# Weighted one-hot of an edge tile: two engines and a four-tile mask, or four tensor_scalar operations on VectorE

### What is the reference?

```python
xn = _layernorm(x)                                    # 6250 nodes x 256
msgs = edge_weight[:, None] * xn[dst]                 # 100,000 edges
gnn = segment_sum(msgs, src, num_segments=6250)       # sorted into tiles by the kernel
x = x + gnn + mix(xn)                                 # mix: linear attention with second moments, 8 heads of 32
x = x + moe_ffn(_layernorm(x))                        # 16 experts, the best 2 of each token
```

### What was edited?

VectorE makes the one-hot of each tile in one tensor_scalar: it compares the column numbers with the tile's places (one scalar for each partition) and multiplies by the tile's weights (a second). ScalarE's activations for it, and the semaphore between the two engines, are gone. ScalarE's query code is otherwise in the same order.

```diff
-            def offsets(q):
-
-                if 4 * q < 2 * EP:
-                    if 4 * q >= 2 * EB:
-                        act.wait_ge(s_pair, ORDER["edge", 2 * q - EB + 1] + 1)
-                    act.wait_ge(s_recs, NRB)
-                    for t in range(4 * q, 4 * q + 4):
-                        act.activation(wd[t % (2 * EB)], iotaP, ACT.Square, scale=-1.0, bias=locA[:, t:t + 1]).then_inc(s_off, 1)
...
             def key_turn(s):
                 k = s % 2
-                if s >= SKIP:
-                    offsets(2 * (s - SKIP) + 2)
                 act.wait_ge(s_bias, s + 2)
...
                     evac_xT(s + 1, 1 - k)
-                if s >= SKIP:
-                    offsets(2 * (s - SKIP) + 3)
                 act.wait_ge(s_kd, s + 1)
...
-                ahead(0)
-                features(0)
-                ahead(1)
-                features(1)
-                ahead(2)
-                features(2)
-                ahead(3)
-                if z < 2 * NQB - 1:
-                    turn_q(z + 1)
-                ahead(4)
-                features(3)
-                for i in range(5, len(mine)):
-                    ahead(i)
+                for g in range(4):
+                    if g == 3 and z < 2 * NQB - 1:
+                        turn_q(z + 1)
+                    features(g)
...
             def weights(q):
 
                 if 4 * q < 2 * EP:
-                    mine = wdA[:, 4 * q % (2 * EB):4 * q % (2 * EB) + 4, :]
-                    v.wait_ge(s_off, 4 * (q + 1))
-                    v.scalar_tensor_tensor(out=mine, in0=mine, scalar=0.0,
-                                           in1=wA[:, 4 * q:4 * q + 4].unsqueeze(2).broadcast_to([P, 4, P]),
-                                           op0=ALU.is_equal, op1=ALU.mult).then_inc(s_d, 1)
+                    for t in range(4 * q, 4 * q + 4):
+                        a = v.tensor_scalar(wd[t % (2 * EB)], iotaP, locA[:, t:t + 1], wA[:, t:t + 1], ALU.is_equal, ALU.mult)
+                    a.then_inc(s_d, 1)
```

More of the change, by code:

```diff
@@ L479, in program @@
         s_add = sem("s_add")
-        s_off = sem("s_off")
         s_etab = sem("s_etab")
@@ L962, in _ @@
             for s in range(NK):
-                if s == SKIP:
-                    offsets(0)
-                    offsets(1)
                 key_turn(s)
[L967 to L970, removed]
             def turn_q(z):
@@ L984, in query_half @@
                 n = P * width(z // 2)
-                mine = [e // 2 + 2 for e in range(first_edge(z), first_edge(z + 1)) if e % 2 == 0]
                 def features(g):
@@ L993, in features @@
                         act.activation(feat[g % 2][h][:, 0:n], bank[h][:, 0:n], ACT.Square).then_inc(s_feat, 1)
-                def ahead(i):
-                    for q in mine[i:i + 1]:
-                        offsets(q)
-                ahead(0)
-                features(0)
-                ahead(1)
-                features(1)
-                ahead(2)
-                features(2)
-                ahead(3)
-                if z < 2 * NQB - 1:
-                    turn_q(z + 1)
-                ahead(4)
-                features(3)
-                for i in range(5, len(mine)):
-                    ahead(i)
+                for g in range(4):
+                    if g == 3 and z < 2 * NQB - 1:
+                        turn_q(z + 1)
+                    features(g)
             turn_q(0)
```

### What does the profiler show before the change?

One profiled execution on the slowest core, in us unless ns is written; L12 is line 12 of the kernel. 1 busy time (PEld: TensorE's weight loads), 2 busy tenths in 40 slices (PEclk: granted clock), 3 DMA queues, 4 the chain that ended last, 5 costly groups with the idle time before them and its releaser, 6 DMA issues.

```text
span 2324.9 us, 43084 instructions
## 1 busy us (share of the span) xinstructions
PE 1867.5 (80%) x11890; PEld 1256.7 (54%) x11938; DVE 1524.7 (66%) x3822; ACT 1092.2 (47%) x3069; POOL 1360.3 (59%) x1265
## 2 busy tenths in 40 slices
PE   4657676788988888799999999996748999999930
PEld 2435453455555455445455545545637888888820
DVE  5999998888888888755555555665653333333348
ACT  3736562333333333355666566653623444444433
POOL 1164344777777777677777777772773555333333
PEclk9769887899999999999999999996559999999975
DMA  8411011233333333233433343386764555555573
GB/s 293 142 41 34 25 29 25 78 89 87 88 92 89 89 89 89 81 104 113 121 113 113 112 121 113 112 97 142 245 199 80 93 95 94 94 93 93 94 233 136
DMA packets 160920, 248.21 MB, mean 107 GB/s; under 512 B 26161, under 2 KB 122803, under 8 KB 160756
## 3 DMA queue, kind: packets, MB, share of 16 engines
q0 software_dynamic: 64496, 144.32, 26.5%
q1 hardware_dynamic: 93300, 99.37, 14.0%
q10 hardware_dynamic: 2960, 2.57, 0.4%
HBM read 182.25 MB, written 63.91 MB: 106 GB/s over the span
## 4 chain that ended last, share of the span: by engine, by line
PE 39%; POOL 6%; issue 5%; DVE 4%; DMA 2%; ACT 2%; DVEq 0%; SPq 0%; POOLq 0%; ACTq 0%
PE bqk L2119 9%; PE bank L2099 9%; PE b L1850 6%; PE bank L1975 3%; PE bqk L1986 3%; POOL big L795 3%; POOL z_dram L804 3%; PE b L1864 2%; DMA big<-xn_dram,big 1%; PE b L2089 1%; DVE big L1636 1%; PE b L1852 1%; PE bqk L1994 1%; PE bqk L1993 1%; DVE st L1160 1%
## 5 line engine op out<-in xcount | busy, mean ns | idle before, releaser
L795 POOL DMA_INDIRECT big<-xn_dram,big x832 | 852.9, 1025 | 298.3 <-issue 220.5
L1850 PE MATMUL b<-big 128*128 128x256 f32 x1468 | 395.8, 395 | 10.5 <-DVE acc L1402 4.7
L1850 PEld LDWEIGHTS b<-big 128*128 128x128 f32 x1468 | 262.7, 193 | 174.0 <-DVE acc L1402 77.4
L824 POOL DMA_INDIRECT sum_dram<-mid,idxy x113 | 175.4, 1552 | 276.8 <-ACT mid L1067 209.0
L1402 DVE TENSOR_TENSOR acc<-acc,b 128x256 f32 x465 | 193.5, 416 | 211.3 <-PE b L1850 163.0
L935 ACT ACTIVATE big<-big 128x128 f32<-128x128 f32 x832 | 265.5, 403 | 34.3 <-PE b L1850 16.5
L2119 PE MATMUL bqk<-big,mid 128*128 x896 | 220.9, 389 | 29.4 <-issue 28.0
L2099 PEld LDWEIGHTS bank<-late,mid 128*128 128x128 f32 x1808 | 221.6, 193 | 5.7
L2099 PE MATMUL bank<-late,mid 128*128 128x128 f32 x1808 | 222.0, 276 | 0.0
L1725 DVE TENSOR_TENSOR mid<-bqk,mid 128x256 f32<-128x256 f32 x112 | 47.5, 425 | 242.5 <-PE bqk L2119 242.5
L2119 PEld LDWEIGHTS bqk<-big,mid 128*128 128x128 f32 x896 | 161.0, 189 | 66.4 <-issue 48.3
(11 more groups left out here) (336 smaller groups left out, 3491.9 us busy)
## 6 DMA issues: line engine op xcount, KB each, us to landing
big<-w SPq DMA_DIRECT2D x32, 512.0 KB
mid<-z_dram SPq DMA_DIRECT2D x114, 130.0 KB, 2.1
mid<-b SPq DMA_DIRECT2D x113, 128.0 KB, 3.3
big<-xn_dram,big POOLq DMA_INDIRECT x832
sum_dram<-mid SPq DMA_DIRECT2D x19, 640.0 KB, 11.0
big<-sum_dram SPq DMA_DIRECT2D x18, 640.0 KB, 8.9
acc<-x_pad SPq DMA_DIRECT2D x10, 640.0 KB, 6.5
xn_dram<-big SPq DMA_DIRECT2D x9, 640.0 KB, 3.3
```

Source lines behind the costliest of these rows:

```text
L795: pool.indirect_dma_start(out=gx[t % GB], out_offset=None, in_=xn_dram, in_offset=bass.IndirectOffsetOnAxis(ap=dstA[:, t:t + 1], axis=0)). ...
L824: pool.indirect_dma_start(out=sum_dram[t % 2], in_=yo[t % 4], in_offset=None, out_offset=bass.IndirectOffsetOnAxis(ap=idxy[t % 4][:, 0:1], ...
L1850: a = pe.matmul(ps_pair[p % 2][:, 0:C], wd[t % (2 * EB)], gx[t % GB], start=(j == 0), stop=(j == 1))
```

### How fast was the old version?

| | before |
|---|---|
| measured, median of three | 2326.84 us |
| the profiled execution's own time | 2326.72 us |
| its span in the profile | 2324.9 us |
| PE busy | 1867.5 us (80%) |
| DVE busy | 1524.7 us (66%) |
| ACT busy | 1092.2 us (47%) |
| POOL busy | 1360.3 us (59%) |

### What happened to the run time?

About level: a run takes 0.34% more time than it did.

The kernel after the change took 2335.29 us (median of 11 runs, 2330.21 to 2338.01), beside 2326.7 us for the kernel before (12 runs): a ratio of 1.0034, 95% interval 1.0025 to 1.0043. It is slower by about 8 us. The profiled execution took 2335.19 us, with a span of 2333.4 us against 2324.9.

The account below looks back on a forecast made before the run. The prediction took VectorE's packed stretch to bound the key turns and TensorE the query stage. It summed 2326.8 + 14 (key turns) - 4 (given back) to about 2337 us, range 2318 to 2354.

Parts of the forecast that it names:

- One quad on the path, the other free: In each key turn, VectorE work added to one of two quads lengthens the path; the other, made while VectorE waits, is free.
- The price of four operations: Packed quad of a key turn: four small operations take 0.86 to 1.13 us against 0.61; 14 us taken over 45 turns.
- half slope: VectorE tensor_scalar: time per column is half the 1.03 ns a column of a tensor_tensor.
- fixed part: VectorE operations: 155 ns for each operation, whatever its number of columns.
- What the query stage gives back: Query halves: TensorE sets the pace, busy 49.82 of 50 us; 4 us given back for waits at transitions and the end.
- The way to a faster kernel: Scalar reading hides behind the operation before; ScalarE's freed time gains TensorE some 10 us: 2317 us; faster given 0.25.
- Slower gathers as a third cause: Small operations slow GpSimd's gathers, busy 38.11 of 50 us, adding to the slower side; no size or own chance given.

### Why was the prediction right, and which of its sizes were off?

**The main cause.** The change makes the kernel slower because one of the two quads of one-hots in each key turn is made in a stretch where VectorE has no idle time and TensorE waits for its last product. The four tensor_scalars hold VectorE 1.03 us there against 0.65, and a key turn grows from 11.88 to 12.25 us: 17.2 us over the stage. With that one quad alone put back, the kernel took 2313.4 us, 0.49% less than the kernel before, and the key stage was 525.6 us, to the tenth as before; the rest is what the query stage gives back. With the same operations and that quad moved to where VectorE waits, it took 2303.1 us, 0.88% less than before.

**The outcome.** Forecast were 2337 us and slower; measured 2335.3 us, 0.34% slower. The mechanism was right, and that the number is this close is partly luck: the loss in the key turns and the gain in the query stage were both taken too small, by 3.2 and by 6.1 us, and 1.4 us lie in stages that the forecast left out.

**One quad on the path, the other free: right.** The first quad takes 1.05 us from its start to VectorE's next operation before the change and after it, since VectorE had been waiting for ScalarE's squares. With this quad alone put back the kernel took 2336.1 us, 0.50% above the kernel before (0.33 to 0.68%), so nothing came back.

**The price of four operations: right in kind, the value taken from its range too low.** The forecast built one operation from a half slope, a fixed part and 68 ns for each scalar, gave 0.25 to 0.5 us for a quad and took 14 us for 45 turns, 0.31 us a turn. Measured: 0.38 us for the quad, 0.37 for the turn, 17.2 us for the stage. Its model was better than the value that it took: it gives 221 ns for an operation without scalars, 289 with one and up to 357 with two, and the median durations are 221, 283 and 340 ns. The scalars are the cause. The operations start 257 ns apart with two scalars, 196 with one and 136 with none; with none, the stage took 525.3 us and its loss was gone. The half slope holds too: after a tensor_tensor of 128 columns the next operation starts 202 ns later, 66 ns more than the 136, and half of the slope of 1.03 ns a column (from 508 ns for 343 columns and some 0.68 us for 512) makes an estimated 66 ns over 128 columns. The Trainium skill, "VectorE: DVE Perf Modes", section "The perf-mode tier table (the rule you actually need)", gives fp32 tensor_scalar in SBUF 2x and tensor_tensor 1x; these numbers agree.

**What the query stage gives back: mis-sized.** The forecast gave back 4 us, as it saw TensorE full there (49.82 of 50 us) and ScalarE and VectorE at ease. In the two traces the query stage got shorter by 10.1 us, 4.6 over the first 21 of 25 intervals and 5.5 over the last four. With the query stage alone in the new way the kernel was 0.32% (0.21 to 0.43%) faster than before, some 7 us. The step that failed was to read a full TensorE in the middle of the stage as the state of all of it. At both ends TensorE waited for gathered rows: 11.4 us before the change, 2.1 after it, and 0.2 to 4.2 in the six other kernels with the new query stage. Those beside the old mask operation took 1039 ns on average and the others 953; beside the new operations it is 963 ns. That the old operation made the gathers late is read from the traces and not shown by a run of its own, since ScalarE's work was always taken away together with it. VectorE's waits for ScalarE, 21.2 us in this stage, did not reach TensorE.

**The way to a faster kernel**, that reading the scalars hides behind the operation before: it does not, at 60 ns each. Its other half, that TensorE gains some 10 us, came true in the query stage (10.1 us), but in waits for gathers and not in waits for ScalarE, and it is smaller than the loss.

**Slower gathers as a third cause: they did not get slower.** In the key turns the mean gather took 1086 ns before and 1091 after, and in the query stage it fell from 978 to 957. The Trainium skill, "SBUF — State Buffer", section "Who interferes with whom", says that a tensor_scalar in a two-port mode and GpSimd lock each other out of the ports that they share, whoever issues first. If such locks occur here they are short: in the query stage a gather beside one of the new operations took 9 ns more than the others.

**The clock: no cause either.** In the key turns the granted clock was 0.98 before and 0.94 after, which looks like a cause. But with the packed quad put back it was 0.95, and the stage took 525.6 us as before at 0.98.

### What carries over to other kernels?

What an operation costs depends on whether its engine is packed there: look along the engine's own timeline for the stretch that another engine waits on, and count only what is put into it; the same work placed where the engine waits anyway turned a loss of 0.34% into a gain of 0.88%. A small operation with scalars from tiles has a price per scalar, so split one wide operation into several small ones only after that sum (here 4 x 257 ns against 0.65 us). And a change that moves work between engines can be right in one stage and wrong in another: try it stage by stage, and look at the ends of a stage as well as its middle for what the full engine waits for.

### What did the runs show of the hardware that was not expected?

- A scalar read from a tile adds 60 ns to the distance between starts of VectorE operations over 128x128, one or two alike in price for each, and it is not hidden behind the operation before.
- The old mask operation (128x512, two inputs in SBUF) lengthened an indirect gather that GpSimd issued beside it in the query stage: 1039 ns on average against 953. Beside the four tensor_scalars it was 963 against 954.
- A lower granted TensorE clock can be free. Windows of the key turns, 440 to 960 us, of the kernel with the packed quad in the old way and of the one with the quad moved:

```profile
440.00:960.00 520.00, 459.50 (x2171) 280.45 (x2170) 472.07 (x1135) 144.13 (x433) 378.34 (x350) 0.95 0.30 89
```

```profile
440.00:960.00 520.00, 445.34 (x2214) 269.72 (x2216) 506.21 (x1289) 94.16 (x265) 376.62 (x359) 1.00 0.31 91
```

  A mean of 0.95 is short stretches at 1.2 GHz among 2.4 GHz, 49.9 of the 525.6 us of the stage; the kernel before had 21.1 us of them and the same 525.6. TensorE's records get longer (459.50 us busy, 446.74 before), and its waits for VectorE's products get shorter, 60.4 us over the stage in place of 75.1. In the moved kernel TensorE does more work in the same window (2214 matmuls against 2171) in less busy time, at a granted clock of 1.00.
- A tensor_scalar over 128x16 took 0.36 us close behind the moved quad and 0.17 us in the kernel after the change; why was not looked into.
